# Value products of the second attention: probabilities as weights, results with queries on partitions

**Trace summary.** The page is one execution under the profiler, slowest core; times in us unless marked ns, Lnnn a source line. Parts: engine busy times, 40 slices in busy tenths (PEclk is TensorE's granted clock), DMA queues, the critical chain, the costliest instruction groups (busy, mean ns, idle before and its releaser), DMA issues.

```text
span 412.1 us, 8062 instructions
## 1 busy us (share of the span) xinstructions
PE 327.1 (79%) x2723; PEld 242.7 (59%) x2723; DVE 229.2 (56%) x683; ACT 172.0 (42%) x343; POOL 146.7 (36%) x174
## 2 busy tenths in 40 slices
PE   0998989889999999999999996612699787887500
PEld 0756557457666676664666665602699777776500
DVE  2728699497845424286777778388143333323132
ACT  8242323532474454446677772100344332332231
POOL 9111120110635422312000004002777777777622
PEclk9999999999999999999999998555599999999955
DMA  7910000000132333466334001100111112112182
GB/s 215 373 19 2 0 0 2 1 2 0 40 77 49 87 97 91 163 222 192 98 97 121 12 2 52 51 1 2 45 53 45 49 49 51 46 49 44 37 228 77
DMA packets 31785, 29.25 MB, mean 71 GB/s; under 512 B 4961, under 2 KB 27687, under 8 KB 31362
## 3 DMA queue, kind: packets, MB, share of 16 engines
q1 hardware_dynamic: 29250, 24.08, 19.8%
q0 software_dynamic: 2496, 4.66, 4.2%
HBM read 21.38 MB, written 7.80 MB: 71 GB/s over the span
## 4 chain that ended last, share of the span: by engine, by line
PE 29%; issue 9%; POOL 8%; DVE 7%; DMA 4%; ACT 1%; SPq 1%; POOLq 0%; ACTq 0%; DVEq 0%
PE bank L1176 20%; POOL arena L579 6%; PE bank L1433 5%; POOL expert_out L593 2%; PE bank L1451 2%; DMA expert_out<-arena,to_i 2%; DMA arena<-normed,from_i 1%; DMA shared<-expert_out 1%; PE bank L1285 1%; DVE shared L1130 1%; DVE shared L1128 1%; SPq L472 1%; PE bank L1457 1%; PE bank L1517 0%; DVE X L1169 0%
## 5 line engine op out<-in xcount | busy, mean ns | idle before, releaser
L605 ACT ACTIVATE arena<-bank 128x128 f32<-128x128 f32 (+1 forms) x71 | 23.1, 352 | 91.1 <-PE bank L1517 61.1
L543 POOL TENSOR_SCALAR veps<-mv 128x4 f32<-128x4 f32 x16 | 4.0, 250 | 147.9 <-DVE mv L786 147.8
L579 POOL DMA_INDIRECT arena<-normed,from_i x39 | 38.4, 986 | 19.8 <-issue 11.0
L593 POOL DMA_INDIRECT expert_out<-arena,to_i x39 | 39.5, 1013 | 12.3 <-issue 11.1
L1176 PE MATMUL bank<-arena 128*128 128x128 f32 x312 | 43.1, 283 | 0.0
L1176 PE MATMUL bank<-w_s,arena 128*128 x312 | 41.8, 278 | 0.0
L1176 PEld LDWEIGHTS bank<-arena 128*128 128x128 f32 x312 | 39.5, 198 | 0.0
L1176 PE MATMUL bank<-W,spec 128*128 128x128 f32 (+1 forms) x128 | 37.8, 439 | 1.8 <-ACT arena L605 1.8
L1176 PEld LDWEIGHTS bank<-w_s,arena 128*128 128x128 f32 x312 | 38.6, 195 | 0.1
L1164 DVE COPY arena<-bank 128x128 f32<-128x128 f32 x39 | 11.4, 292 | 48.7 <-DMA expert_out<-arena,to_i 32.1
L1176 PE MATMUL bank<-xT,up_s 128*128 128x512 f32 x72 | 37.7, 605 | 0.0
(11 more groups left out here) (199 smaller groups left out, 633.4 us busy)
## 6 DMA issues: line engine op xcount, KB each, us to landing
w_s<-in_w SPq DMA_DIRECT2D x2, 1024.0 KB, 5.8
shared<-expert_out SPq DMA_DIRECT2D x8, 256.0 KB, 5.1
stack<-w_s SPq DMA_DIRECT2D x8, 192.0 KB, 2.8
shared<-stack SPq DMA_DIRECT2D x16, 96.0 KB
stack<-arena SPq DMA_DIRECT2D x8, 192.0 KB, 4.2
arena<-stack SPq DMA_DIRECT2D x16, 96.0 KB
w_s<-in_w SPq DMA_DIRECT2D x2, 768.0 KB, 8.2
X<-in_x_t SPq DMA_DIRECT2D x4, 256.0 KB, 7.2
```

What stands on the lines that cost most here:

```text
L579: nc.gpsimd.indirect_dma_start(ex[:, i % NX], None, normed[:, :], bass.IndirectOffsetOnAxis(ap=from_i[:, i:i + 1], axis=0)).then_inc(ex_lo ...
L593: nc.gpsimd.indirect_dma_start(expert_out[:, :], bass.IndirectOffsetOnAxis(ap=to_i[:, i:i + 1], axis=0), ey[:, i % 4], None, bounds_check= ...
L605: return nc.scalar.activation(dst, src, ACT.Copy)
```

**Starting point.**

| what | value |
|---|---|
| measured time, median of 3 | 414.31 us (413.11 to 415.25) |
| the profiled execution's own time / its span | 413.9 us / 412.1 us |
| TensorE busy, whole span | 327.1 us (79%) |
| VectorE / ScalarE busy, whole span | 229.2 us (56%) / 172.0 us (42%) |
| steps of the second attention (first to last row maximum) | 176.7 to 243.4 us |
| granted TensorE clock, 180 to 250 us / 260 to 270 us | 1.00 / 0.50 |
| ScalarE copy of 128x128 in the stretch 185 to 300 us | 48 of mean 275 ns |

**Task.**

```python
scores = jnp.einsum('bhqd,bhkd->bhqk', Q, K) * DK ** (-0.5)
scores = jnp.where(mask == 0, -jnp.inf, scores)
attn = jax.nn.softmax(scores, axis=-1)
out = jnp.einsum('bhqk,bhkd->bhqd', attn, V)
out = out.transpose(0, 2, 1, 3).reshape(q.shape[0], q.shape[1], D)
return out @ Wo.T + bo
```

**Patch.** The turned probabilities (128 keys x 64 queries of one sequence) become the weights and the 18 value columns the moving data. The result lies in PSUM with 64 queries of each sequence on partitions and the 4 x 18 columns side by side, as the division wants it. The copy of the heads, their turn, the fill of the two banks with zeros ahead of the loop and three semaphores go; value products now wait until VectorE has divided the result two steps back. VectorE takes its step 3 instead of 4 iterations behind, and the loops are one iteration shorter. The late turn and query product of group 3 move from one PSUM bank to another. The loops over sequences (outer) and pairs (inner) keep their order.

```diff
-            def copy_heads(n):
-                act.wait_ge(pv_done, n + 1)
-                if n >= 2:
-                    act.wait_ge(heads_turned, n - 1)
-                copy(oraw[:, n % 2], o_b[n % 2][:, 0:P]).then_inc(oraw_copied, 1)
...
             def attend(n):
-                m = n - 4
+                m = n - 3
...
                 if 0 <= m < NS:
-                    dve.wait_ge(heads_turned, m + 1)
-                    ob = ot_b[:, 0:P].rearrange("p (j c) -> p j c", j=HB)
+                    dve.wait_ge(pv_done, m + 1)
+                    ob = o_b[m % 2][:, 0:HB * VC].rearrange("p (j c) -> p j c", j=HB)
...
             def values(n):
                 t, half = divmod(n, 2)
                 pe.wait_ge(prbT_copied, n + 1)
-                if n >= 2:
-                    pe.wait_ge(oraw_copied, n - 1)
+                if n < 2:
+                    pe.wait_ge(scaled_ready, NE * NG)
+                else:
+                    pe.wait_ge(o_ready, n - 1)
                 for b in range(2):
                     for j in range(HB):
-                        last = mm(o_b[n % 2][32 * j:32 * j + VC, b * S:(b + 1) * S], V2[:, 2 * t + b, half * HB + j, :],
-                                  prbT[:, n % 2, j, b * S:(b + 1) * S], tile_position=(0, 32 * j))
+                        last = mm(o_b[n % 2][b * S:(b + 1) * S, j * VC:(j + 1) * VC], prbT[:, n % 2, j, b * S:(b + 1) * S],
+                                  V2[:, 2 * t + b, half * HB + j, :])
                 last.then_inc(pv_done, 1)
-
-            def turn_heads(n):
-                pe.wait_ge(oraw_copied, n + 1)
-                if n >= 1:
-                    pe.wait_ge(o_ready, n)
-                nc.tensor.transpose(ot_b[:, 0:P], oraw[:, n % 2], id_s[:, :]).then_inc(heads_turned, 1)
...
-            for n in range(NS + 6):
+            for n in range(NS + 5):
```

More of the change, by code:

```diff
@@ L246, in build @@
         oT = Ct[:, 8:10, :]
-        oraw = Ct[:, 10:12, :]
         orec = sb("orec", [P, 2, HB, 2])
@@ L345, in build @@
         pv_done = sem("pv_done")
-        o_filled = sem("o_filled")
         o_ready = sem("o_ready")
-        oraw_copied = sem("oraw_copied")
-        heads_turned = sem("heads_turned")
         oT_ready = sem("oT_ready")
@@ L360, in build @@
         turn_b = {(r, g): bank[g % 2] if r == 2 else bank[7] for r in range(PT) for g in range(NG)}
-        turn_b[0, 1], turn_b[1, 3] = bank[6], bank[5]
+        turn_b[0, 1] = bank[6]
         up_b, spread_b, acc_b, logit_b = bank[0:2], bank[2:4], bank[4:6], [bank[7], bank[3]]
         side_b = bank[6]
-        s_b, prbT_b, o_b, ot_b, y_b = [bank[4], bank[6]], bank[0:2], bank[2:4], bank[7], bank[5]
+        s_b, prbT_b, o_b, y_b = [bank[4], bank[6]], bank[0:2], bank[2:4], bank[5]
         NS = 2 * NT
@@ L730, in _ @@
                     copy_prbT(n - 1)
-                if 2 <= n <= NS + 1:
-                    copy_heads(n - 2)
                 if n == 3:
@@ L735, in _ @@
                 if n == 4:
-                    copy_whole(NG + 3, y_b)
-                if n >= 7 and n % 2 == 1:
-                    copy_oT((n - 7) // 2)
+                    copy_whole(NG + 3, turn_b[1, 3])
+                if n >= 6 and n % 2 == 0:
+                    copy_oT((n - 6) // 2)
             for g in range(NG):
@@ L1015, in _ @@
             early_norms = {
-                NS: (norm_stats, 0), NS + 2: (norm_stats, 1), NS + 4: (norm_apply, 0), NS + 5: (norm_apply, 1),
-                NS + 6: (norm_stats, 2), NS + 7: (norm_stats, 3)}
+                NS - 1: (norm_stats, 0), NS + 1: (norm_stats, 1), NS + 3: (norm_apply, 0), NS + 4: (norm_apply, 1),
+                NS + 5: (norm_stats, 2), NS + 6: (norm_stats, 3)}
             def attend(n):
-                m = n - 4
+                m = n - 3
                 t, half = divmod(m, 2)
@@ L1045, in attend @@
                                             orec[:, m % 2].unsqueeze(3).to_broadcast([P, HB, 2, DK]), ALU.mult).then_inc(o_ready, 1)
-                if n >= 9 and n % 2 == 1:
-                    add_heads((n - 9) // 2)
+                if n >= 8 and n % 2 == 0:
+                    add_heads((n - 8) // 2)
                 if n in early_norms:
@@ L1057, in _ @@
             attend(1)
[L1058 to L1061, removed]
             add_group(NG - 1)
@@ L1065, in _ @@
             norm_apply(2, NG - 1)
-            for n in range(3, NS + 8):
+            for n in range(3, NS + 7):
                 attend(n)
@@ L1474, in _ @@
                 if n == 1:
-                    pe.wait_ge(o_filled, 1)
                     pe.wait_ge(v_copied, B // 8)
-                if n == 6:
-                    pe.wait_ge(whole_copied, 2 * NG)
                 if 1 <= n <= NS:
                     values(n - 1)
-                if 2 <= n <= NS + 1:
-                    turn_heads(n - 2)
                 if n == 3:
@@ L1485, in _ @@
                 if n == 4:
-                    queries(3, y_b)
+                    queries(3, turn_b[1, 3])
+                if n >= 5 and n % 2 == 1:
+                    turn_values((n - 5) // 2)
                 if n >= 6 and n % 2 == 0:
-                    turn_values((n - 6) // 2)
-                if n >= 7 and n % 2 == 1:
-                    outputs((n - 7) // 2)
+                    outputs((n - 6) // 2)
             for g in range(NG):
```

**After the run.** The edit cost 2.4% of the run time.

The changed kernel took 423.46 us (median of 4 runs, 423.34 to 425.73) against 414.07 us (413.11 to 415.25) in the runs of the kernel before beside it: 1.0238 times as long, 95% interval 1.0195 to 1.0282. It is slower by about 9.4 us.

What follows compares the result with a forecast made beforehand. The prediction took TensorE to bound the second attention's steps, with weight loads setting the value product's rate. It summed 414.3 + 9.6 for slower steps - 1 at the loop's end to 423 us, between 412.5 and 426.

Steps and rivals of the forecast that it cites:

- TensorE sets the pace: Second attention's steps: TensorE busy all 10.00 us of the stretch, so the removed ScalarE copy and zero fill buy nothing there.
- a product would cost about 0.85 us: Value product after the change: 16 records of about 53 ns, half the 106 ns of records with 128 weight columns.
- the 0.54 us that the value projection's mean would give: Strongest way of not being slower: weight loads at the alternating 34 ns, step 0.54 against 0.52 us, kernel about 413 us.
- the turn of the heads would give back its 0.17 us a step: TensorE, behind each value product: the removed turn counted at its full 0.17 us within the old 0.52 us a step.
- 29 of 32 steps would grow by 0.33 us: Steps paced by TensorE: each grows by 0.85 - 0.52 = 0.33 us, +9.6 us in all.
- the shorter chain at the end: End of the loop: a copy (0.28 us), a turn (0.33 us) and their handovers drop out, about -1 us.

**Why the prediction was right on the time, and which of its terms was off.**

The main cause is the price of weight loads. With the turned probabilities as weights, each of the 16 records of a value product loads 64 float32 columns in order to move 18. Read in the program's order, the records for one half of the array start 58 ns apart, and the eight of one half are issued ahead of the eight of the other, whose first starts only 0.26 us into the product. So a product takes 0.83 us, where the old form (18 weight columns, 64 moving, four column groups in turn) took 0.35 us. Three measurements carry this. Putting the two halves of the array in turn, with the very same loads, brought a product to 0.58 us and the kernel from 423.46 to 417.07 us. Splitting each product into two with 32 weight columns, twice as many records, left a product at 0.82 us. And the gate product of the same kernel has 128 weight columns for 8 moving ones: from one record to the next on the same columns, 32, 64 and 128 weight columns make 32, 58 and 112 ns.

The Trainium skill, page "TensorE: Matmul & The Clock Gate", section "LDWEIGHTS (loading the stationary operand)", says that a load's time goes by its columns, in ns the columns divided by 1.2, which by that page is an estimate of 53 ns for 64. The traces come near it for records that follow each other on the same columns: 58 ns. The page "TensorEngine Tiling (Array Packing)" of the Trainium skill, section "Key Properties", says that different tiles can load weights and multiply in parallel. The run with the halves in turn agrees: its records start in pairs 7 ns apart, a pair every 58 ns, as often as one record alone on its half.

Step by step:

- That TensorE sets the pace, so that the removed ScalarE copy buys nothing: right. TensorE is busy for all 10.00 us of a stretch in the middle of the stage in both kernels. ScalarE's busy time in that stretch fell from 7.38 to 5.79 us, VectorE's from 7.91 to 7.06, and the step still grew.
- That a product would cost about 0.85 us, by half of the gate product's mean of 106 ns a record, and not the 0.54 us that the value projection's mean would give, which alternates halves: right, 0.83 us. The choice between the two rows was the decisive one. What separates them, the order over the halves, was shown by swapping it. That the figure is so close is partly luck: it has 16 loads of 53 ns one after the other, where those of one half start 58 ns apart and the second half overlaps the end of the first.
- That the turn of the heads would give back its 0.17 us a step: wrong, and this is the term that was mis-sized. It gave back about 0.09 us. Behind the turn, the output product of a tile took 0.32 us and the turn of a tile 0.20 us; directly behind a value product the same two take 0.42 and 0.26 us. The traces show why for the output product: behind a turn its weight load starts 0.17 us ahead of it, behind a value product only together with it. Putting a turn that nobody reads back behind the value product brought the two to 0.32 and 0.21 us and lengthened two steps by 0.17 us, not by 0.34.
- That 29 of 32 steps would grow by 0.33 us, 9.6 us in all: too low. From the first turn of probabilities to the last, 31 steps, the stage grew by 11.87 us, 0.38 us a step. Per step, most of the miss is the turn that gave back too little. The early steps, which carry other work besides, grew too: the first six by 0.36 us each.
- That the shorter chain at the end would give back about 1 us: right as a net figure, 1.06 us from the last turn of probabilities to the last row normalisation. That stretch also holds the last two value products, each 0.48 us longer now, so what dropped out may be worth more.

So the stage grew by 10.8 us where the forecast had 8.6 (9.6 less 1), and the whole by 9.4 us. The rest of the profiled span was 1.3 us shorter, in work that the change doesn't touch and whose length differs by 3 us among five profiles; 0.6 us of it were there 16 us after the start, long before the changed steps. That the total came within 0.5 us of the forecast is luck to this extent: two misses offset each other.

Some things stay open. Why the second half starts only behind the fifth record of the first is not known. The weight columns of a record are also the partitions of its result, so no run here tells the load apart from something else that goes by them. That the moving side sets the 58 ns is unlikely, since the value projection moves 64 columns a record in place of 18 and its pairs start 58 ns apart as well; it wasn't tried by itself. And why a full-width product directly behind a value product gets no early load is not shown.

**What to carry to other kernels.**

Swapping which operand is the weights swaps what a product costs: price it by weight columns loaded as well as by columns moved, and look in the same trace for a product with the same shape of weights and the same order over the array. Where results go to different column groups, put the loop over the groups innermost; here that order alone was worth 6.4 us. An instruction may be covering part of the weight load of the one behind it, so its removal can bring less than its own start-to-start time: here 0.09 of 0.17 us.

**What was not expected of the hardware.**

- A transpose of 128 columns that costs 0.17 us start to start was worth only 0.09 us, since the float32 product behind it (128 weight columns) runs 0.06 to 0.10 us longer once it is gone. Behind the turn, the output product's weight load started 0.17 us early; directly behind a value product it didn't.
- Read in the program's order, two halves of the array don't slow each other: records with 64 weight columns start 58 ns apart on one half, and with the halves in turn a pair starts every 58 ns, its two records 7 ns apart. That took the product from 0.83 to 0.58 us. The value projection of the same kernel, with 64 moving columns in place of 18, has the same 58 ns.
